# Attention heads and FFN on one core: contexts in steps 7, 10 and 15, twelve exact probability buffers, wide maxima in equal halves

### Which function is being tuned?

```python
xn = layernorm(x)
q, k, v = heads(xn @ Wq.T), heads(xn @ Wk.T), heads(xn @ Wv.T)      # 16 heads of 32
attn = softmax(where(causal, -inf, q @ k.T / sqrt(32)))
s = (attn @ v).reshape(b, t, 512) @ Wo.T
hidden = silu(xn @ W1.T) * (xn @ W3.T)                              # 2048 channels
g = silu(fwht(hidden) @ W2.T)                                       # Hadamard transform of 2048
out = x + s * g
```

### Which lines change?

- Contexts: the four steps of a group were multiplied in slots 6, 10 and 14 of a head (counted from its first), and are now in slots 7, 10 and 15. ScalarE's copies of the finished contexts move from steps 7 and 3 to steps 8 and 4. The maxima's transpose stays in step 7 and so now follows directly on a group of contexts.
- Each of the 12 steps has its own pair of probability buffers of exactly its width; before, 8 pairs of 512 columns went round.
- Row tiles 4 to 7 of the maxima used one matmul of 512 columns and one with the rest, at least 256; now two equal halves. The order of the row tiles changes from 7 0 6 1 5 2 4 3 to 7 0 5 1 6 2 4 3, and one maximum moves from step 2 to step 3.
- The FFN's matmuls are dealt 3 to 5 a step instead of 4, 48 a head as before.
- The step whose scores are issued behind the FFN matmuls is step 3 instead of step 2.
- tanh and gate write to the hidden tile in place; the buffer between them is gone.

```diff
 QK_STORES = 2 * 16
 STEPS = [(c, k) for c in range(NC) for k in range(TPC * (c + 1))]
 NS = len(STEPS)
-MAX_ORDER = [7, 0, 6, 1, 5, 2, 4, 3]
-NE, NP = 4, 8
+MAX_ORDER = [7, 0, 5, 1, 6, 2, 4, 3]
+NE = 4
 SLOTS = NH * NS
 DRAIN = 6
 FFN_PRE = 8
-MAX_AT = [-3, -2, -1, 0, 1, 2, 4, 5]
+MAX_AT = [-3, -2, -1, 0, 1, 3, 4, 5]
 FIRST_MAX_AT = [None, None, 0, 1, 2, 3, 4, 5]
 MT_AT = 7
-NARROW_LAST = (2,)
+NARROW_LAST = (3,)
 V_TOP = 1024.0
 LOWEST = -3e38
-COPY_AT = [7, 3]
+CTX_AT = [7, 10, 15]
+COPY_AT = [8, 4]
 W13_AT = 2
 WO_AT = [0, 1, 12, 13]
 WV_AT = {9: (0, 1), 10: (2, 3)}
...
 NB = 4
 GROUPS = 4
 GMM = 3 * KT
+FFN_SHARE = [4, 5, 4, 3, 5, 3, 4, 4, 4, 3, 5, 4]
 NORM_AT = [(1, 0), (1, 1)]
 FFN_ALL = NH * GROUPS * GMM
...
     even, last = SLOTS - NS, SLOTS + 2
     if g < even:
-        return FFN_PRE + (g + 1) * GROUPS * GMM // NS
+        return FFN_PRE + (g + 1) // NS * GROUPS * GMM + sum(FFN_SHARE[:(g + 1) % NS])
     done = FFN_PRE + even * GROUPS * GMM // NS
     return min(FFN_ALL, done + (FFN_ALL - done) * (g + 1 - even) // (last + 1 - even))
...
             w13_hi = [w13_hi0, sb("w13_hi1", [P, 2, D], F32R, r)]
             w13_lo = [w13_lo0, sb("w13_lo1", [P, 2, D], F32R, r)]
             expd = [*stage, sb("expd3", [P, W], F32, r)]
-            p_hi = [sb(f"p_hi{i}", [P, W], F16, r) for i in range(NP)]
-            p_lo = [sb(f"p_lo{i}", [P, W], F16, r) for i in range(NP)]
-            gate_t = sb("gate_t", [P, W], F32, r)
+            widths = [min(W, (c + 1) * W - k * P) for c, k in STEPS]
+            p_hi = [sb(f"p_hi{s}", [P, widths[s]], F16, r) for s in range(NS)]
+            p_lo = [sb(f"p_lo{s}", [P, widths[s]], F16, r) for s in range(NS)]
             o_sb = [sb(f"o_sb{i}", [P, TPC, VN], F32, r) for i in range(NC)]
             rden = [sb(f"rden{i}", [P, TPC], F32, r) for i in range(NC)]
             qk_st.insert(0, sb("qk_st0", [P, 2, S], F32R, r))
...
             need, end = max(c * W, k * P), (c + 1) * W
             return min(need, end - 2 * P), need, end
-        def max_bank(t):
-
-            return M[:].rearrange("p b w -> p (b w)") if t >= TPC else X[:, 0, :]
+        def max_parts(t):
+
+            half = (t + 1) * P // 2
+            if t >= TPC:
+                return M[:].rearrange("p b w -> p (b w)")[:, W - half:W + half], [(0, half), (half, 2 * half)]
+            return X[:, 0, 0:(t + 1) * P], [(0, (t + 1) * P)]
         def had_bank(a):
...
         def masks_before(n, s):
             return n * NT + sum(diagonal(i) is not None for i in range(s))
+
+        def hidden_part(n, c):
+
+            return hidden[:, n % NH:n % NH + 1, c * W:(c + 1) * W]
         def max_slots(j):
...
             for r, at in enumerate(max_slots(j)):
                 if at is not None:
                     MAX_PLAN.setdefault(at, []).append((j, r))
+        CTX_PLAN = {}
+        for q in range(0, SLOTS, TPC):
+            at = min(q // NS * NS + CTX_AT[q % NS // TPC], SLOTS + 2)
+            CTX_PLAN.setdefault(at, []).append((q, q + TPC))
         MT_PLAN = {NS * (j - 1) + MT_AT: j for j in range(1, NH)}
         WO_PLAN = {SLOTS - NS + at: kt for kt, at in enumerate(WO_AT)}
         GROUP_PLAN = {}
...
                 act.wait_ge(exp_done, q + 1)
                 if diagonal(s) is not None:
                     act.wait_ge(mask_done, masks_before(n, s) + 1)
-                after(act, pv_done, q - NP + 1)
-                act.activation(p_hi[q % NP][:, 0:end - need], expd[q % NE][:, 0:end - need], ACT.Copy
+                after(act, pv_done, q - NS + 1)
+                act.activation(p_hi[s][:], expd[q % NE][:, 0:end - need], ACT.Copy
                                ).then_inc(p_hi_done, 1)
             def copy_o(n, c):
...
             def tanh(n, c):
                 act.wait_ge(ffn_ps, n * GROUPS + 2 * c + 1)
-                after(act, hidden_done, n * NC + c)
-                act.activation(gate_t[:], F[0][:, 0, :], ACT.Tanh, scale=0.5).then_inc(tanh_done, 1)
+                if n == 3 * KT and c == 0:
+                    act.wait_ge(wht_stored, D // P * 16)
+                act.activation(hidden_part(n, c), F[0][:], ACT.Tanh, scale=0.5).then_inc(tanh_done, 1)
             def w13_high(n):
...
                 width = (t + 1) * P
                 dve.wait_ge(max_ps, n * NT + r + 1)
                 dve.sem_inc(max_begun, 1)
-                dve.tensor_tensor_reduce(out=max_bank(t)[:, 0:width], in0=max_bank(t)[:, 0:width],
+                bank, _ = max_parts(t)
+                dve.tensor_tensor_reduce(out=bank, in0=bank,
                                          in1=causal[:, S - width:S], scale=1.0, scalar=LOWEST, op0=ALU.add,
                                          op1=ALU.max, accum_out=mx[n % 2][:, t:t + 1]).then_inc(max_done, 1)
...
                                          ALU.subtract).then_inc(m_lo_done, 1)
             def probs_lo(q):
-                _, need, end = score_cols(*STEPS[q % NS])
+                s = q % NS
+                _, need, end = score_cols(*STEPS[s])
                 dve.wait_ge(p_hi_done, q + 1)
-                dve.tensor_tensor(p_lo[q % NP][:, 0:end - need], expd[q % NE][:, 0:end - need],
-                                  p_hi[q % NP][:, 0:end - need], ALU.subtract).then_inc(p_lo_done, 1)
+                dve.tensor_tensor(p_lo[s][:], expd[q % NE][:, 0:end - need], p_hi[s][:], ALU.subtract
+                                  ).then_inc(p_lo_done, 1)
             def wo_low(b, kt):
...
             def gate(n, c):
                 dve.wait_ge(tanh_done, n * NC + c + 1)
-                dve.scalar_tensor_tensor(gate_t[:], gate_t[:], 1.0, F[0][:, 0, :], ALU.add, ALU.mult
+                dve.scalar_tensor_tensor(hidden_part(n, c), hidden_part(n, c), 1.0, F[0][:], ALU.add, ALU.mult
                                          ).then_inc(gate_done, 1)
             def hide(n, c):
                 dve.wait_ge(gate_done, n * NC + c + 1)
                 dve.wait_ge(ffn_ps, n * GROUPS + 2 * c + 2)
-                if n == 3 * KT and c == 0:
-                    dve.wait_ge(wht_stored, D // P * 16)
-                dve.tensor_tensor(hidden[:, n % NH:n % NH + 1, c * W:(c + 1) * W], gate_t[:].unsqueeze(1),
-                                  F[1][:], ALU.mult).then_inc(hidden_done, 1)
+                dve.tensor_tensor(hidden_part(n, c), hidden_part(n, c), F[1][:], ALU.mult
+                                  ).then_inc(hidden_done, 1)
             def heads(b):
                 n0 = b * NH
...
             def maxima(n, r):
                 t, q, k = MAX_ORDER[r], q_st[n % NH % 3], k_st[n % NH % 3]
-                end = (t + 1) * P
                 if r == 0:
                     pe.wait_ge(stack_in[n % NH % 3], stacks_loaded(n))
                 if r == 1:
                     after(pe, m_lo_done, n)
                 else:
                     after(pe, max_done, n * NT + r - 1)
-                for at in range(0, end, W):
-                    width = min(W, max(end - at, 2 * P))
-                    mm = pe.matmul(max_bank(t)[:, at:at + width], q[0:STACK, t * P:(t + 1) * P],
-                                   k[0:STACK, at:at + width], start=True, stop=True)
+                bank, parts = max_parts(t) if t else (X[:, 0, 0:2 * P], [(0, 2 * P)])
+                for at, end in parts:
+                    mm = pe.matmul(bank[:, at:end], q[0:STACK, t * P:(t + 1) * P], k[0:STACK, at:end],
+                                   start=True, stop=True)
                 mm.then_inc(max_ps, 1)
             def transpose_maxima(n):
...
                     at = t * P - need
                     o = O[:, 0, (t - c * TPC) * VN:(t - c * TPC + 1) * VN]
-                    pe.matmul(o, p_hi[q % NP][:, at:at + P], v, start=k == 0 and t == c * TPC, stop=False,
+                    pe.matmul(o, p_hi[s][:, at:at + P], v, start=k == 0 and t == c * TPC, stop=False,
                               skip_group_check=True)
-                    mm = pe.matmul(o, p_lo[q % NP][:, at:at + P], v, start=False, stop=t == k,
+                    mm = pe.matmul(o, p_lo[s][:, at:at + P], v, start=False, stop=t == k,
                                    skip_group_check=True)
                 mm.then_inc(pv_done, 1)
...
                         maxima(n0 + jm, r)
                     if g < SLOTS and last:
                         scores(n0 * NS + g)
-                    if g % 4 == 2 and 4 <= g < SLOTS + 4:
-                        for q in range(g - 6, g - 2):
+                    for first, end in CTX_PLAN.get(g, []):
+                        for q in range(first, end):
                             context(n0 * NS + q)
                     if g in MT_PLAN:
                         transpose_maxima(n0 + MT_PLAN[g])
```

### What does the profiler show before the change?

How to read it: one execution, slowest core, us unless ns; L and a number is a source line. 1 busy time by engine, 2 the same in 40 slices (tenths; PEclk the granted TensorE clock), 3 DMA queues, 4 the chain that set the end, 5 groups by cost and what they waited for, 6 DMA issues and landing times. The chain is left out here.

```text
span 990.2 us, 18471 instructions
## 1 busy us (share of the span) xinstructions
PE 962.1 (97%) x6344; PEld 790.0 (80%) x6344; DVE 711.7 (72%) x1438; ACT 559.2 (56%) x1180; POOL 365.1 (37%) x587
## 2 busy tenths in 40 slices
PE   4999999999999999999999999999999999999997
PEld 3878788888888887787788878888888888788886
DVE  7686889898898877746554578888888888743343
ACT  3322776766767768723343247776776776843221
POOL 1996665664654542000001014354454453410000
PEclk9999999999999999999999999999999999999999
DMA  7777243233234213961136712323223222172111
GB/s 248 255 225 220 55 119 87 54 85 78 55 97 108 63 36 108 361 222 53 55 117 234 212 34 75 87 55 92 72 73 86 58 76 55 45 304 79 43 43 42
DMA packets 57996, 110.57 MB, mean 112 GB/s; under 512 B 5552, under 2 KB 22576, under 8 KB 57392
## 3 DMA queue, kind: packets, MB, share of 16 engines
q1 hardware_dynamic: 57904, 109.40, 36.1%
HBM read 75.56 MB, written 33.55 MB: 110 GB/s over the span
## 5 line engine op out<-in xcount | busy, mean ns | idle before, releaser
L994 DVE TENSOR_TENSOR p_lo<-stage,p_hi 128x512 f16<-128x512 f32 (+2 forms) x288 | 193.6, 673 | 68.7 <-ACT p_hi L703 66.9
L693 ACT ACTIVATE stage<-s 128x512 f32<-128x512 f32 (+2 forms) x288 | 152.0, 528 | 100.9 <-PE s L1236 100.9
L1275 PE MATMUL f<-xt_hi,w_hi 128*128 128x512 f32 x512 | 202.1, 395 | 0.0
L1275 PE MATMUL f<-xt_hi,w_lo 128*128 128x512 f32 x512 | 201.9, 394 | 0.0
L1275 PE MATMUL f<-xt_lo,w_hi 128*128 128x512 f32 x512 | 201.5, 394 | 0.0
L703 ACT ACTIVATE p_hi<-stage 128x512 f16<-128x512 f32 (+2 forms) x288 | 159.8, 555 | 13.7 <-POOL stage L561 10.6
L561 POOL TENSOR_SCALAR_AFFINE_SELECT stage<-stage 128x128 f32<-128x128 f32 x192 | 69.0, 367 | 226.6 <-ACT stage L693 226.6
L1236 PE MATMUL s<-qk_st 98*128 98x512 f32 (+2 forms) x384 | 144.7, 378 | 3.6 <-ACT stage L693 2.2
L982 DVE CUSTOM_DVE_ANT_0 m<-m,causal 128x1024 f32<-128x1024 f32 (+3 forms) x128 | 131.5, 1027 | 11.0 <-PE m L1220 11.0
L568 POOL TENSOR_TENSOR w_lo<-w,w_hi 128x256 fp32r<-128x256 f32 x128 | 119.0, 960 | 28.5 <-ACT w_hi L721 27.3
L1275 PEld LDWEIGHTS f<-xt_hi,w_lo 128*128 128x128 f32 x512 | 96.8, 189 | 16.8
(11 more groups left out here) (155 smaller groups left out, 1836.8 us busy)
## 6 DMA issues: line engine op xcount, KB each, us to landing
qk_st<-qk_parts SPq DMA_DIRECT2D x96, 256.0 KB, 4.2
w<-w1w SPq DMA_DIRECT2D x32, 512.0 KB, 3.5
qk_parts<-qk_hi SPq DMA_DIRECT2D x32, 256.0 KB, 2.2
qk_parts<-qk_lo SPq DMA_DIRECT2D x32, 256.0 KB, 2.7
xb<-x SPq DMA_DIRECT2D x8, 512.0 KB, 5.6
wht_in<-w SPq DMA_DIRECT2D x4, 1024.0 KB, 7.9
w_butterflied<-wht_in SPq DMA_DIRECT2D x4, 1024.0 KB, 5.8
stage<-w_butterflied SPq DMA_DIRECT2D x16, 256.0 KB, 4.1
```

Of the source, the lines that this page charges most:

```text
L693: act.activation(expd[q % NE][:, 0:end - need], SB[q % 2][:, 0, need - start:end - start], ACT.Exp).then_inc(exp_done, 1)
L994: dve.tensor_tensor(p_lo[q % NP][:, 0:end - need], expd[q % NE][:, 0:end - need], p_hi[q % NP][:, 0:end - need], ALU.subtract).then_inc(p_ ...
L1275: mm = pe.matmul(F[m][:, 0, :], w, v, start=k == 0, stop=k == GMM - 1)
```

### What were the times without the change?

| what | before |
|---|---|
| median time | 991.86 us |
| profiled execution's own time | 991.9 us |
| its span in the trace | 990.2 us |
| TensorE matmuls busy | 962.1 us (97%) |
| VectorE busy | 711.7 us (72%) |
| ScalarE busy | 559.2 us (56%) |
| GpSimd busy | 365.1 us (37%) |
| granted TensorE clock, mean | 0.998 of full speed |
| TensorE busy from 80 to 420 us (340 us) | 336.07 us |
| TensorE's longest waits in 80 to 420 us: exponentials; row of maxima loaded | 1.0 us in 2 waits; 0.9 us in 1 wait |

### Faster or slower?

Change in run time: -0.49%.

The changed kernel took 986.44 us, the median of four runs (985.46 to 987.8); the kernel before took 992.45 us beside it (991.58 to 993.2). The ratio on record is 0.9951, with a 95% interval of 0.9939 to 0.9964; the two medians alone divide to 0.9939, the lower end of that interval. So the fall is between about 5 us (by the ratio) and 6.0 us (by the medians). The profiled execution of the changed kernel took 987.8 us, the slowest of the four, and has a span of 986.1 us.

The account below looks back on a forecast made before the run. The prediction took TensorE's row of matmuls to bound the stage of the heads. Savings of 2.6 and 1.8 us made 4.4 us, with half a microsecond gained in waits and as much lost in the drain: 987.6 us, range 984.5 to 991.4 us.

Parts of the forecast that it names:

- What sets the time: Stage of the heads: TensorE is busy 336.07 of 340 us, so only shortening its own row of matmuls counts.
- The transpose behind the contexts: Maxima's transpose right behind the contexts: one gap of four a head falls away, 0.08 us, 2.6 us over 32 heads.
- Equal halves of the wide maxima: Row tile 4 of the maxima: 640 columns instead of 768, saving 0.058 us a head, 1.8 us over 32 heads.
- The deal of the FFN: FFN matmuls in the heads' steps: the new deal keeps 48 a head and moves no time by itself.
- The way to the other side: Steps with 3 FFN matmuls: a score matmul waits for a bank, 0.25 us a head, ending at about 995.5 us.
- small waits for exponentials: Waits for exponentials: shrinking them gains perhaps half a microsecond beyond the 4.4 us.
- lost in the drain: The drain, where the last copy of contexts comes one slot later: loses about half a microsecond.

### Why was the prediction right?

The time fell from 992.45 to 986.44 us, ratio 0.9951 (0.9939 to 0.9964); 987.6 us had been predicted, a fall of 4.3 us from the 991.86 us known then. The main cause is two shorter stretches in TensorE's own row of matmuls, repeated in each of 32 heads: one long interval fewer, as the transpose of the maxima now follows directly on a group of contexts, and 128 columns fewer in the maxima of one row tile. A steady head, measured in the second batch, went from 18.15 to 18.03 us; over 32 heads that is 3.9 us. With these two parts alone on the kernel before, the time was 987.33 us, against 992.33 us for the kernel before beside it, and the steady head took 18.02 us. The remaining 2 us or so between the medians match shorter waits in the first batch.

- What sets the time: the prediction took only TensorE's row to count in the stage of the heads. This held. TensorE makes the same 6344 matmuls and is busy for 97% of the span before and after, and a steady head got shorter by what its row lost. The waits counted for more than the prediction gave them, as the last point says.
- The transpose behind the contexts: the prediction took one gap of 0.09 us to vanish, 0.08 us a head and 2.6 us in all, and took it that the weights of the f32 matmul behind short matmuls can't be loaded under them. With the group of contexts and its copy moved back by one step in the changed kernel, and all else kept, the gap behind the contexts and the one behind the transpose were both there again, the head took 18.10 us instead of 18.03 us, and the time was 989.58 us, 3.1 us more. That placing the transpose behind the contexts removes a gap is shown. That the loading of weights makes the gap is argued: the next load starts 0.10 to 0.11 us behind a wide f32 load, but the matmuls ahead are 0.03 us apart, and the surplus is about 0.09 us behind a 512-column and a 256-column matmul alike. The steady part is 0.07 us a head, 2.3 us over 32 heads; the rest of the 3.1 us goes with waits for the row of maxima in the first batch, which that kernel's trace has again (2.1 us in the weight loads between 80 and 400 us, against 0.3 us in the changed kernel).
- Equal halves of the wide maxima: the prediction took 128 columns fewer in one row tile of eight, 0.058 us a head, 1.8 us. It is the tile of 128 rows whose maxima run over 640 keys: it had one matmul of 512 and one of 256 columns, and now has two of 320. With the old cut put back in the changed kernel the time was 988.21 us, 1.8 us more, with 0.06 us a head. The size came out as predicted.
- The deal of the FFN: the prediction gave it no time. Dealt evenly, the changed kernel took 986.57 us, 0.1 us more than with the uneven deal.
- The way to the other side, score matmuls that stall for 0.25 us a head because ScalarE gets less time in steps with 3 FFN matmuls, did not come: over the whole span the weight loads' waits for exponentials rose from 4.7 to 5.4 us, TensorE's own from 2.2 to 2.4 us, and the head got shorter.
- Mis-sized: "half a microsecond more from small waits for exponentials" and "as much lost in the drain", the stretch between the heads of the first batch and those of the second. The waits that shrank were others than the prediction named: those for exponentials didn't, while those for the row of maxima in the weight loads fell from 3.0 to 0.3 us, and one of them had held up TensorE for 0.91 us. With the two parts alone on the kernel before they were 1.2 us, so the other parts of the change have a share in this. In the profiled executions the first batch's 15 heads gained 4.1 us where the second's gained 2.1 us, so about 2 us beyond the steady gain went there. The drain, the 215.2 us from the last transpose of the first batch to the first of the second, took 216.1 us after the change, but 215.0 us in the kernel that differs from it only by the even deal. So no loss can be laid to the copy that comes one slot later. The waits gave more than thought and the loss is not shown, and that is the side on which the 986.4 us lie from the 987.6 us. The prediction had these two terms cancel, and that it still came within 1.2 us owes to their being small beside its 4.4 us.

What stays open is how much of the waits for the row of maxima is in every run of the kernel before. Its 13 runs beside the experiments range from 989.67 to 993.54 us, and there is one trace of it. Nor is it isolated why moving a group of contexts by one step shortens those waits, nor which of the other parts (buffers, order of the maxima, tanh in place) takes the rest of them.

### What carries over to other kernels?

Where one engine is busy throughout, read the distances between the starts of its instructions and look for those longer than the form's usual one: here two of 0.32 us instead of 0.23 us, side by side in the order of work. The busy share of 97% and the list of waits showed neither. In this kernel the short matmuls hid no wide load behind them, so putting two runs of them side by side paid for the step back to wide f32 matmuls once instead of twice, 0.07 us a head. Count columns after a minimum width has been applied: two equal halves made 640 columns of what had been 512 and 256.

### What was unexpected?

- The transpose has 128 moving columns, and still the next matmul starts 0.02 to 0.03 us later in the timeline, as behind a context matmul of 65 columns. The whole cost shows in the interval after that, 0.31 to 0.32 us instead of 0.23 us.
- GpSimd's masks changed with the move of one group of contexts, though nothing of theirs was touched. The page's row of the masks, before:

```profile
L561 POOL TENSOR_SCALAR_AFFINE_SELECT stage<-stage 128x128 f32<-128x128 f32 x192 | 69.0, 367 | 226.6 <-ACT stage L693 226.6
```

after:

```profile
L574 POOL TENSOR_SCALAR_AFFINE_SELECT stage<-stage 128x128 f32<-128x128 f32 x192 | 54.9, 293 | 190.6 <-ACT stage L706 189.9
```

  The mean is 367 ns before and 293 ns after; it was 370 ns with the group moved back and 298 ns with the two parts alone on the kernel before. The traces show what the slow ones ran beside. At one pair of masks, the kernel before:

```profile
256.51 0.99 POOL L561 TENSOR_SCALAR_AFFINE_SELECT stage<-stage 128x128 f32<-128x128 f32 x2
256.41 0.69 DVE L994 TENSOR_TENSOR p_lo<-stage,p_hi 128x512 f16<-128x512 f32 x1
```

and the changed kernel:

```profile
255.24 0.53 POOL L574 TENSOR_SCALAR_AFFINE_SELECT stage<-stage 128x128 f32<-128x128 f32 x2
254.95 1.21 DVE L997 CUSTOM_DVE_ANT_0 m<-m,causal 128x1024 f32<-128x1024 f32 x1
```

  Of all 256 masks of the kernel before, 34 lie for over half of their time beside VectorE's subtraction from the "stage" buffers to the low half of the probability, and these take 0.71 us on average; the 81 beside its reduction of the wide maxima take 0.29 us. After the change 4 lie beside that subtraction. Part of the cost moved rather than went: GpSimd's products of the contexts (ctx_nat) rose from a mean of 534 to 677 ns. What slows the two engines beside each other was not tested, and GpSimd is far from full, 36% of the span, so no gain in time is shown from this.
